# First stage of an attention and feed-forward kernel: ten x buffers, six tiles normalized on GpSimd, copies and first pieces moved

**Trace summary.** How to read it: one execution, slowest core, us unless ns; L and a number is a source line. 1 busy time by engine, 2 the same in 40 slices (tenths; PEclk the granted TensorE clock), 3 DMA queues, 4 the chain that set the end, 5 groups by cost and what they waited for, 6 DMA issues and landing times.

```text
span 1243.6 us, 30611 instructions; the slowest of 8 cores (1236.7 to 1243.6 us)
## 1 busy us (share of the span) xinstructions
PE 1193.2 (96%) x12544; PEld 706.4 (57%) x12544; DVE 458.3 (37%) x915; ACT 671.8 (54%) x764; POOL 281.4 (23%) x392
## 2 busy tenths in 40 slices
PE   3898999999999999999999989999999999999997
PEld 2665776867667586776765544444444444444443
DVE  5964333333433334243257456322212221222122
ACT  5977888898888888989966611111211121112111
POOL 4352222222222223210036687200000000010001
PEclk9999999999999999999999999999999999999999
DMA  9964444445544454530042348621542154215401
GB/s 288 292 209 120 159 143 158 158 139 170 160 135 153 140 184 142 182 124 8 7 115 69 90 139 273 201 98 55 169 153 96 57 170 152 92 61 170 153 30 56
DMA packets 70811, 169.99 MB, mean 137 GB/s; under 512 B 24208, under 2 KB 24464, under 8 KB 70672
## 3 DMA queue, kind: packets, MB, share of 16 engines
q1 hardware_dynamic: 70672, 168.04, 41.8%
HBM read 136.55 MB, written 27.26 MB: 132 GB/s over the span
## 4 chain that ended last, share of the span: by engine, by line
PE 90%; DVE 5%; issue 2%; DMA 2%; ACT 0%; POOL 0%; SPq 0%; DVEq 0%; POOLq 0%; ACTq 0%
PE ps L819 27%; PE ps L630 13%; PE ps L841 12%; PE ps L682 11%; PE ps L712 11%; PE ps L618 9%; PE ps L727 4%; DVE bst_sb L923 2%; DMA xt<-x 2%; PE ps L804 1%; DVE rg L1003 1%; DVE on L1007 0%; PE ps L737 0%; DVE bsr L1015 0%; ACT pt L882 0%
## 5 line engine op out<-in xcount | busy, mean ns | idle before, releaser
L882 ACT ACTIVATE pt<-ps 128x1024 bf16<-128x1024 f32 x576 | 528.8, 974 | 105.2 <-PE ps L682 95.1
L819 PE MATMUL ps<-x2t,gu 128*128 128x512 bf16 x1536 | 335.9, 380 | 0.5 <-DVE x2t L1035 0.5
L819 PEld LDWEIGHTS ps<-x2t,gu 128*128 128x128 bf16 x1536 | 150.0, 98 | 179.9 <-issue 2.6
L901 ACT ACTIVATE sil<-ps 128x512 bf16<-128x512 f32 x96 | 57.3, 597 | 294.2 <-PE ps L819 294.2
L712 PEld LDWEIGHTS ps<-vg,pt 128*128 128x128 bf16 x4352 | 169.1, 98 | 61.3 <-ACT pt L882 16.3
L630 PE MATMUL ps<-xatt,wsl 128*128 128x512 bf16 x768 | 196.4, 385 | 2.6 <-DVE kt L949 1.9
L712 PE MATMUL ps<-vg,pt 128*128 128x65 bf16 x4352 | 185.5, 193 | 11.6 <-DVE on L1007 8.4
L682 PE MATMUL ps<-qt,kt 64*128 64x256 bf16 (+1 forms) x2304 | 170.3, 266 | 1.1 <-ACT pt L882 0.8
L1100 DVE TENSOR_TENSOR hT<-sil,ps 128x512 bf16<-128x512 bf16 x96 | 66.1, 688 | 253.0 <-ACT sil L901 253.0
L841 PE MATMUL ps<-wd,hT 128*128 128x512 bf16 x720 | 156.1, 379 | 0.0
L618 PE MATMUL ps<-wsl,xatt 128*128 128x128 bf16 x2048 | 134.4, 220 | 3.1 <-DVE qt L951 3.1
(11 more groups left out here) (57 smaller groups left out, 647.6 us busy)
## 6 DMA issues: line engine op xcount, KB each, us to landing
gu<-gub SPq DMA_DIRECT2D x96, 512.0 KB, 3.3
xt<-x SPq DMA_DIRECT2D x32, 512.0 KB, 6.9
stage<-wqkv SPq DMA_DIRECT2D x24, 512.0 KB, 4.5
stage<-wgate SPq DMA_DIRECT2D x24, 512.0 KB, 6.0
stage<-wup SPq DMA_DIRECT2D x24, 512.0 KB, 6.3
gub<-wbf SPq DMA_DIRECT2D x48, 256.0 KB, 5.5
stage<-wdown SPq DMA_DIRECT2D x24, 512.0 KB, 5.9
rowbuf<-x SPq DMA_DIRECT2D x16, 512.0 KB, 3.9
```

The lines of the kernel that those rows point to most:

```text
L819: m = t.matmul(ps[:, 2 * (n % 2) + w, :], gu[:, n % 4, w, dc, :], x2t[:, c, dc, :], start=(dc == 0), stop=(dc == DC - 1))
L882: a.activation(out=dst, in_=src, func=AF.Exp, scale=0.125)._wait_ge(qk_ok, tile + 1).then_inc(exp_ok, 1)
L901: a.activation(out=sil[:, n % 2, :], in_=ps[:, 2 * (n % 2), :], func=AF.Silu, scale=DEQ).then_inc(silu_ok, 1)
```

**Timings so far.**

| | before |
|---|---|
| time, median of 3 | 1245.91 us (1243.55 to 1246.94) |
| time of the profiled execution | 1245.24 us |
| span of its slowest core | 1243.6 us |
| TensorE matmul busy in the span | 1193.2 us (96%) |
| ScalarE busy | 671.8 us (54%) |
| VectorE busy | 458.3 us (37%) |
| GpSimd busy | 281.4 us (23%) |

**Reference program.**

```python
x = x + layernorm(attn(layernorm(x), norm_w, Wq, Wkv, Wout, Wg))   # 16 heads of 64, causal,
                                                                   # rmsnorm first, sigmoid gate per head
x = x + layernorm(ffn(layernorm(x), w_gate, w_up, w_down))         # int32 weights / 127,
                                                                   # down(silu(gate) * up), hidden 3072
```

**Modification.** The x buffers, and the small buffers of scales beside them, grow from eight to ten. Tiles 4 to 7 get their statistics one by one and no longer in pairs. Tiles 9, 13, 17, 21, 25 and 29 are normalized by GpSimd, right behind the scales of their group, and no longer by ScalarE. VectorE copies tiles 2, 10, 18 and 26 (before: every fourth, eight in all), ScalarE the other 28. The first slot's k piece stands behind tile 3 (before: 6), its v piece behind tile 5 (before: 7 and 8); the other slots stay where they were. The q pieces are evacuated behind four tiles, no longer five. Semaphore `xn_ok` becomes two, one for each engine that normalizes.

```diff
 FFN_SEQ = {u: n for n, u in enumerate(_ffn)}
 NFIRST_UNITS = 7
 
-STAT_GROUPS = [(t, 1) for t in range(4)] + [(t, 2) for t in range(4, NTILE, 2)]
-ACT_COPIES = [t for t in range(NTILE) if t % 4 != 2]
-DVE_COPIES = [t for t in range(NTILE) if t % 4 == 2]
+SINGLES = 8
+NX = 10
+STAT_GROUPS = ([(t, 1) for t in range(SINGLES)]
+               + [(t, 2) for t in range(SINGLES, NTILE, 2)])
+XN_POOL = [t for t in range(9, NTILE, 4)]
+XN_ACT = [t for t in range(NTILE) if t not in XN_POOL]
+DVE_COPIES = [t for t in range(NTILE) if t % 8 == 2]
+ACT_COPIES = [t for t in range(NTILE) if t not in DVE_COPIES]
+
+COPIES_BEHIND_XN = {1: (0,), 2: (1,), 3: (3,), 5: (4,), 6: (5,), 7: (6,), 8: (7,)}
+for _t in range(10, NTILE + 2):
+    COPIES_BEHIND_XN[_t] = (_t - 2,)
 
 
 def first_index(kind, p):
...
 
 
 def group_of_tile(t):
-    return t if t < 4 else 4 + (t - 4) // 2
+    return t if t < SINGLES else SINGLES + (t - SINGLES) // 2
+
+
+CHUNKS = {t: [] for t in range(-8, NTILE + 12)}
+CHUNKS[3] = [("k", 0, 0), ("k", 0, 1)]
+CHUNKS[5] = [("v", 0, 0), ("v", 0, 1)]
+CHUNKS[8] = [("gate", 0, 0)]
+for _s in range(1, NSB):
+    _t = 4 * _s + 6
+    CHUNKS[_t] = [("k", _s, 0), ("k", _s, 1)]
+    CHUNKS[_t + 1] = [("v", _s, 0)]
+    CHUNKS[_t + 2] = [("v", _s, 1), ("gate", _s, 0)]
+    if _s % 2:
+        CHUNKS[_t + 3] = [("q", _s // 2, 0), ("q", _s // 2, 1)]
+
+EVACUATIONS = {t: [] for t in range(NTILE + 12)}
+for _t, _chunks in CHUNKS.items():
+    for _kind, _p, _half in _chunks:
+        if _kind != "gate" and _half == 1:
+            _behind = {3: 5, 5: 7}.get(_t, _t + (4 if _kind == "q" else 5))
+            EVACUATIONS[_behind].append((_kind, _p))
 
 
 def chunks_after(t):
-
-    s, k = divmod(t - 6, 4)
-    if s < 0 or s >= NSB:
-        return []
-    if k == 0:
-        return [("k", s, 0), ("k", s, 1)]
-    if k == 1:
-        return [("v", s, 0)]
-    if k == 2:
-        return [("v", s, 1), ("gate", s, 0)]
-    return [("q", s // 2, 0), ("q", s // 2, 1)] if s % 2 else []
+    return CHUNKS[t]
 
 
 ROWS_BY_SLOT = ((), (), (), (2, 3), (4, 5), (6, 7, 8, 9), (10, 11, 12, 13), ())
...
         def own_tile(ap_dc, i):
             c0 = (i // 2) * 512 + (i % 2) * 256
             return ap_dc[:, c0:c0 + 128]
+
+        def wait_xn(eng, t):
+
+            if t in XN_POOL:
+                eng.wait_ge(xn_pool, XN_POOL.index(t) + 1)
+            else:
+                eng.wait_ge(xn_act, XN_ACT.index(t) + 1)
 
         def tp_bank(t):
             return ps[:, t % 4, :].bitcast(BF16)
...
             sp.dma_start(out=normw[:], in_=normw_in).then_inc(norm_in, 16)
             load_unit(0)
             for t in range(4, NTILE):
-                if t >= 8:
-                    sp.wait_ge(xn_ok, t - 7)
-                sp.dma_start(out=xt[:, t % 8, :], in_=x_tile(t)).then_inc(x_ld[t % 8], 16)
+                if t >= NX:
+                    wait_xn(sp, t - NX)
+                sp.dma_start(out=xt[:, t % NX, :], in_=x_tile(t)).then_inc(x_ld[t % NX], 16)
                 if t == 5:
                     load_unit(1)
                 elif t == 7:
...
 
             def first_scales(gi, chain):
                 t, n = STAT_GROUPS[gi]
-                a, b = t % 8, t % 8 + n
+                a, b = t % NX, t % NX + n
                 p.wait_ge(stats_ok, gi + 1)
                 p.tensor_scalar(vr[:, a:b], mv[:, a:b, 1], 1.0 + EPS_R, EPS_R * EPS_L,
                                 ALU.mult, ALU.add)
                 p.tensor_scalar(nmx[:, a:b], mv[:, a:b, 0], -1.0, None,
                                 ALU.mult).then_inc(pool_chain, 1)
                 p.wait_ge(pool_chain, chain + 1)
-                if t >= 8:
-                    p.wait_ge(xn_ok, t + n - 8)
+                for k in range(t - NX, t + n - NX):
+                    if k >= 0:
+                        wait_xn(p, k)
                 p.tensor_tensor(rs[:, a:b], vr[:, a:b],
                                 minus_half[:, 0:1].broadcast_to([128, n]),
                                 ALU.pow).then_inc(pool_chain, 1)
                 p.wait_ge(pool_chain, chain + 2)
                 p.tensor_tensor(nmr[:, a:b], nmx[:, a:b], rs[:, a:b],
                                 ALU.mult).then_inc(rs_ok, 1)
+                for k in range(t, t + n):
+                    if k in XN_POOL:
+                        p.wait_ge(rs_ok, gi + 1)
+                        p.wait_ge(tp_ok, k - 3)
+                        p.tensor_scalar(xn[:, k % 4, :], xt[:, k % NX, :],
+                                        rs[:, k % NX:k % NX + 1], nmr[:, k % NX:k % NX + 1],
+                                        ALU.mult, ALU.add).then_inc(xn_pool, 1)
                 return chain + 2
 
-            groups_before = {0: range(4), 1: (4,), 2: (5,),
-                             4: range(6, len(STAT_GROUPS))}
+            groups_before = {0: range(4), 1: (4, 5), 2: (6, 7),
+                             4: range(8, len(STAT_GROUPS))}
             chain = 0
             for u, what in enumerate(WUNITS):
                 for gi in groups_before.get(u, ()):
...
                     t.wait_ge(xatt_act, ACT_COPIES.index(tile) + 1)
 
             def transposes(tile):
-                t.wait_ge(xn_ok, tile + 1)
+                wait_xn(t, tile)
                 if tile >= 4:
                     wait_copied(tile - 4)
                 bank = tp_bank(tile)
...
                     gate_tiles(p)
                     return
                 if kind == "k" and half == 0:
-                    t.wait_ge(xatt_dve, p + 1)
-                    t.wait_ge(xatt_act, 3 * (p + 1))
+                    for tile in range(4 * p, 4 * p + 4):
+                        wait_copied(tile)
                 project(0, first_index(kind, p), half)
 
             t.wait_ge(const_in, 16)
...
                        tp_bank(t).rearrange("p (d c) -> p d c", d=DC)).then_inc(xatt_act, 1)
 
             for t in range(NTILE + 2):
-                if t < NTILE:
+                if t in XN_ACT:
                     a.wait_ge(rs_ok, group_of_tile(t) + 1)
                     if t >= 4:
                         a.wait_ge(tp_ok, t - 3)
-                    a.activation(out=xn[:, t % 4, :], in_=xt[:, t % 8, :], func=AF.Identity,
-                                 scale=rs[:, t % 8:t % 8 + 1],
-                                 bias=nmr[:, t % 8:t % 8 + 1]).then_inc(xn_ok, 1)
-                if t - 2 in ACT_COPIES:
-                    copy_tile(t - 2)
+                    a.activation(out=xn[:, t % 4, :], in_=xt[:, t % NX, :], func=AF.Identity,
+                                 scale=rs[:, t % NX:t % NX + 1],
+                                 bias=nmr[:, t % NX:t % NX + 1]).then_inc(xn_act, 1)
+                for k in COPIES_BEHIND_XN.get(t, ()):
+                    if k in ACT_COPIES:
+                        copy_tile(k)
 
             a.wait_ge(gate_mm, 1)
             a.activation(out=gates[:].rearrange("p t h -> p (t h)"),
...
             def tile_stats(gi, chain):
                 t0, n = STAT_GROUPS[gi]
                 for t in range(t0, t0 + n):
-                    v.wait_ge(x_ld[t % 8], 16 * (t // 8 + 1))
+                    v.wait_ge(x_ld[t % NX], 16 * (t // NX + 1))
                     for hf in range(2):
                         i = v.bn_stats(bst[:, 2 * (t % 4) + hf, :],
-                                       xt[:, t % 8, hf * 512:(hf + 1) * 512])
+                                       xt[:, t % NX, hf * 512:(hf + 1) * 512])
                 i.then_inc(dve_chain, 1)
                 return chain + 1
 
             def tile_means(gi, chain):
                 t0, n = STAT_GROUPS[gi]
                 v.wait_ge(dve_chain, chain)
-                if t0 >= 8:
-                    v.wait_ge(rs_ok, group_of_tile(t0 + n - 9) + 1)
+                if t0 >= NX:
+                    v.wait_ge(rs_ok, group_of_tile(t0 + n - 1 - NX) + 1)
                 for t in range(t0, t0 + n):
-                    i = v.bn_aggr(mv[:, t % 8, :],
+                    i = v.bn_aggr(mv[:, t % NX, :],
                                   bst[:, 2 * (t % 4):2 * (t % 4) + 2, :])
                 i.then_inc(stats_ok, 1)
 
...
                 i.then_inc(proj_ev, 1)
 
             def behind(t):
-                if t - 4 in DVE_COPIES:
-                    copy_tile(t - 4)
-                for kind, p, half in chunks_after(t - 5):
-                    if kind != "gate" and half == 1:
-                        evacuate(0, first_index(kind, p))
+                k = t - (1 if t < 4 else 4)
+                if k in DVE_COPIES and not 4 <= t < 8:
+                    copy_tile(k)
+                for kind, p in EVACUATIONS[t]:
+                    evacuate(0, first_index(kind, p))
 
             for gi, (t0, n) in enumerate(STAT_GROUPS):
                 chain = tile_stats(gi, chain)
```

More of the change, by code:

```diff
@@ L185, in build_program @@
         mask_in = sem("mask_in")
-        x_ld = [sem(f"x_ld{k}") for k in range(8)]
+        x_ld = [sem(f"x_ld{k}") for k in range(NX)]
         stats_ok = sem("stats_ok")
```

(10 more changed lines are left out.)

**Estimate beforehand.** Several engines bind in turn before 80 us, with ScalarE's normalized tiles deciding the last transpose; ScalarE's 3.4 us plus perhaps 1 us of early waits gives about 4.4 us, so 1241.5 us, range 1237.5 to 1246.

**Effect.** New time over old: 1.0032, so close to no change.

The kernel after takes 1249.17 us (median of 6 runs, 1248.48 to 1250.43), the kernel before, run beside it, 1245.61 us (1243.55 to 1246.94). The ratio is 1.0032, with a 95% interval from 1.0022 to 1.0042: it is slower by 3.6 us. The profiled execution took 1248.69 us, the span of its slowest core, here core 0, is 1246.8 us.

A forecast was written before the change was run, and what follows sets the result against it.

The forecast's parts named there:

- ScalarE loses 3.4 us of work: First 80 us: six normalized tiles leave ScalarE (7.4 us), four copies join it (4.0 us), net 3.4 us less.
- the start some 1 us of waits: Start of the kernel: perhaps 1 us of early waits saved, with single tiles 4 to 7 saving a little.
- ScalarE's normalized tiles decide when the last transpose can run: First stage: ScalarE's tiles set the last transpose, ending at 76.95 us, so its 3.4 us saving brings that earlier.
- into its idle time before 30 us: Before 30 us: TensorE, busy for only 9.86 of 30 us, takes its first k and v pieces there.
- stops being second in line afterwards: After 30 us: TensorE, with 26.54 of 30 us busy, is no longer second in line once pieces move earlier.
- The durations: First stage, per tile: 1.24 us for a normalized tile, 0.99 for a ScalarE copy, 0.65 for a VectorE copy.
- GpSimd had room: First stage: GpSimd, busy for 10.60 of 30 us, has room for six tiles even at twice ScalarE's time.
- the work behind the last transpose stayed 8.4 us: Behind the last transpose, until TensorE's first wait at 85.32 us: 8.4 us of TensorE work stay unchanged.
- ten buffers bring little: Transfers of x: ten buffers bring little, as DMA already runs at 0.92 to 0.96; no time given.
- The way named to a slower end: GpSimd's tiles delay next groups' scales: ScalarE waits 8.4 us against 3.4 gained; 1250.9 us. Slower by over 0.3%: chance 0.09.
- VectorE's 2.6 us of copies less: First stage: VectorE loses four copies of 0.65 us, 2.6 us.

**Why the prediction was wrong.**

The prediction was 1241.5 us, 4.4 us faster, because ScalarE loses 3.4 us of work and the start some 1 us of waits. Measured were 1249.17 us, 3.6 us slower than the kernel before.

**The main cause.** VectorE sets the pace of the first stage, and the change made it wait for TensorE. VectorE takes the statistics of every tile and also evacuates the k, v and q pieces, in program order. Before, it waits for no piece between 30 and 69 us; after, 4.6 us on the mean of the cores, and the last transpose begins 3.4 us later (80.5 us for 77.1). The two go together: VectorE's last statistics less these waits come at 68.3 to 68.7 us in the kernel after and in the four kernels that undo a part of it, however much each waits (1.3 to 4.6 us), and the last transpose follows the last statistics by 6.9 to 7.4 us in every kernel that was run. In the kernel before the last statistics come at 70.2 with no wait, 1.6 us later; three more copies of 0.65 us stand ahead of them there, though no run tried fewer copies alone.

**The step that failed: "ScalarE's normalized tiles decide when the last transpose can run".** From 30 to 60 us ScalarE was busy for 28.48 of 30 us and VectorE for 28.32, and the fuller one was taken for the one that binds. With the six tiles moved to GpSimd and nothing else changed, ScalarE fell to 23.4 us, and yet the last transpose began at 77.0 us (77.1 before) and the time was 0.9993 (0.9980 to 1.0006) of the kernel before's. The chain of waits of the kernel before runs through VectorE from 30 to 63 us and through TensorE alone from there to 85 us; the prediction read only its end:

```profile
33.73 1.87 DVE bst_sb L923 x3
...
59.22 2.48 DVE bst_sb L923 x4
...
63.35 1.07 PE ps L618 x16
```

The Trainium skill (Perfetto Trace Analysis, Identifying the Most-Contended Engine) takes the engine with the highest occupancy as the one to work on first; of these two that would be ScalarE from 30 to 60 us, by 0.16 us, and the run decides otherwise.

**The second step that failed: the first k and v pieces go "into its idle time before 30 us", and TensorE "stops being second in line afterwards".** They do go there, but three things follow, none of them in the sum, and TensorE became what VectorE waits for.
- VectorE must evacuate the first k piece behind tile 5 (before: 11), where TensorE, at half its later speed, still needs 3.57 us for it: VectorE waits 3.3 us on core 1. For VectorE this takes the place of 5.1 us that it had waited for x, and its statistics of tiles 12 to 15 still come earlier than before. For GpSimd it does not: its scales of tiles 8 and 9 come 1.1 us later on the mean of the cores (32.3 us for 31.1), and TensorE's second k piece begins 1.6 us later (38.3 us for 36.7). With the first slot's pieces at their old place that piece begins at 36.3 us.
- On core 1 TensorE is left with 0.66 us of work from 26 to 30 us. On every core its granted clock falls from 1.00 (2.4 GHz) to 0.50 (1.2 GHz) between 28 and 32 us and stays there until 41 to 44 us. The second k piece then takes 3.1 to 3.6 us for 1.89, and VectorE waits 1.9 to 2.7 us for it. With 26 matmuls whose results nobody reads put into the gaps the clock stayed at 1.00 and the last transpose came 1.5 us earlier. The Trainium skill (TensorE: Matmul & The Clock Gate, What's actually happening) has the same two levels, the lower one after idleness; the trace agrees.
- The q pieces were now evacuated one tile sooner, by then from a TensorE that was late: VectorE waits 1.2 to 1.8 us for the first and 0.5 us for the second, ahead of its last statistics. With the q evacuations alone put back, the last transpose came 2.3 us earlier.

Both repairs together, the added matmuls and the later q evacuations, gave 3.8 us, and the first slot's pieces at their old place, with all else left in, 3.1 us: a last transpose at 76.7 and 77.4 us for 77.1.

**What held.** The durations did (1.24, 1.00 and 0.65 us a tile, 1.20 on GpSimd), though ScalarE's busy time fell by 2.7 us and not by 3.4. GpSimd had room, and the work behind the last transpose stayed 8.4 us. That ten buffers bring little fits (DMA share 0.91 and 0.95 in the first and second 30 us, for 0.92 and 0.96), but they were not tried alone. About the 1 us of early waits is there at tiles 14 and 15, whose statistics come 1.2 us earlier, and is lost behind them. The way named to a slower end, GpSimd's tiles ahead of the scales of the next groups, at six times 1.4 us and 1250.9 us, came near the measured time by luck: in the kernel after it shows once, behind tile 9, where ScalarE waits 1.2 us on every core for the scales of tiles 10 and 11, and the six tiles alone moved nothing. VectorE's 2.6 us of copies less, named but kept out of the sum, was the one saving on the engine that binds; three of the four fewer copies stand ahead of the last statistics, 1.9 us, and the waits took more than that.

**What stays open.** The kernel with both repairs and the one with the first pieces at their old place have their last transpose about where the kernel before has it, yet their ratios are 1.0009 and 1.0010, with intervals that begin at 0.9997 and 0.9998. If a microsecond is lost there, it is behind the first stage. In each of the five profiled kernels with the whole change, repaired or not, TensorE waits on some cores 3.8 to 5.3 us at the longest for the transfer that brings the last transposed slot of the attention; in the two profiles of the kernel before and the one with the six tiles alone at most 1.4. Which part of the change does this was not settled.

**What to carry to other kernels.**

Where two engines are nearly full, busy time does not say which one binds; follow the chain through the whole stage, or take work off one and see whether the end of the stage moves. An engine that runs in program order and both feeds a pipeline and empties another engine's results should not reach a result before it is there: unless the wait takes the place of another, it shifts all that stands behind it. So an evacuation is placed by when the result is ready; here the q evacuations one tile sooner cost 2.3 us. Work moved out of a sparse stretch of TensorE leaves a sparser one; here the clock fell in it, and what then ran at the lower clock was a piece that VectorE waited for.

**What was not expected of the hardware.**

The granted clock is shown as 1.00 from the start of the trace, but the first k piece takes 3.57 us at 19.32 us in the kernel after and a q piece of equal size 1.89 at 44.84, and on core 1 eight transposes take 1.01 us at 16.95 and 0.61 at 28.66, just the two durations that belong to 0.50 and 1.00 later on. In the kernel before, on its core 1, they take 1.01 us still at 26.22 and 0.61 from 32.41 on, all under 1.00. So ahead of its first change the column does not show the speed at which matmuls run; their durations do.

The order in which VectorE takes its work was seen at full price: on core 1 it stood idle for 3.28 us ahead of the first evacuation, with the next tile's statistics right behind it. They began at 23.61 us; in the kernel before, those of the same tile began at 19.54. The Trainium skill (TensorE: Matmul & The Clock Gate, Architectural detail) has VectorE and ScalarE as strictly first in, first out; the trace agrees.
